# A token's routing weights carried at the end of its gathered row, and a GpSimd program without loops or index copies

## The chip, the cores and the metric

One core of a Trainium2 chip runs one program on five engines: TensorE (PE, matmuls; its weight loads are listed apart as PEld), VectorE (DVE), ScalarE (ACT), GpSimd (POOL) and SyncE (SP, which here only issues DMAs). Each engine works through its own queue in order and waits on semaphores. The metric is the time of one execution on the device, in microseconds.

## What is computed

A linear recurrence over time with a projection, a residual and a layer norm; then a mixture of 8 experts, of which each token takes its best 2, a residual and a second layer norm. 8 x 512 tokens of width 256, hidden width 1024.

```python
x = layernorm(x + scan(tanh(a), b * x) @ w_out.T + b_out)      # (8, 512, 256)
logits = x @ router_w.T                                         # 8 experts
probs = softmax(logits)
top_w, top_i = top_k(probs, 2)
top_w = top_w / sum(top_w)                                      # two weights a token
comb = sum_k top_w[k] * one_hot(top_i[k])
y = gelu(x @ w1[e]) @ w2[e]                                     # for every expert e
x = layernorm(x + sum_e comb[e] * y[e])
```

## The kernel before

*Stages.* First come 16 chunks of 256 tokens: load, scan, projection, first norm, logits. The normed rows are stored twice: as float32 rows of xs_rows (the residual, onto which the experts' results are added later) and, split into a high and a low float16 half, as 1024-byte rows of xh_rows. Then the routing, mostly on VectorE: softmax, the two best experts (oh1, oh2, line 885 ends it), a rank for each of the 8192 (token, expert) pairs, and from it an index table: slots are filled expert by expert in tiles of 256 slots (two columns of 128), each slot holding a token. Two one-hot matrices are multiplied on TensorE (line 600) to bring the token numbers into slot order, and VectorE turns the product into three columns of indices for each tile, idx[:, 0..2] (lines 964 to 976): the token's row in xh_rows, the place of its weight in w_rows, and the row of xs_rows for the result. There is room for 39 tiles; 36 are used with these inputs.

*The weights.* The two weights of a token (lines 948 to 952, already multiplied by the scale uny) are transposed on TensorE (line 604), copied (line 986) and stored by SyncE as a list w_rows (line 381). SyncE's program has this store behind its last loads of w2 (load_w2(4) to load_w2(7), lines 368 to 378). ScalarE squares each loaded matrix (line 652) for the largest element; VectorE takes the maximum (line 931) between the first and the second half of the one-hots, GpSimd carries it across the partitions (line 467), and from it come the scales by which every expert's w1 and w2 are split into float16 halves (split_high on ScalarE, line 735, split_low on VectorE, line 958).

*The tile loop.* The same work for each tile j, spread over the engines with lags (skewed):
- GpSimd, step s: gather(s) fetches 2 x 128 rows of xh_rows into xg; scatter(s - 3) adds 2 x 128 result rows onto xs_rows; gather_w(s - 1) fetches 2 x 128 single weights into wsl. Each of the three first copies its column pair out of idx into a small tile (ix, iy, iw; line 471) and waits for that copy. The steps 6 to 33 are a loop with register addresses, the rest is written out, the last 5 tiles under a condition.
- SyncE: transpose_g(s) transposes the gathered rows (line 389).
- TensorE, step s: up(s - 1), 48 matmuls (lines 619 to 621), then down(s - 2), 48 matmuls (lines 637 to 639).
- ScalarE: gelu (line 745) and copy_y (line 754), which scales each row of the result by its slot's weight wsl.
- VectorE: split (lines 997 and 999), which cuts the gelu's output into two float16 halves; in the first steps split_low of the next experts too.
Buffers of a tile are doubled; g, the gelu's output, is single. After the loop the rows are loaded again, normed and stored.

## Time and profile before

| | |
|---|---|
| median of 3 runs | 639.11 us (637.12 to 640.09) |
| span of the profiled execution | 636.9 us, 2.2 below the median |
| busy: PE, PEld | 481.4 us, 413.1 us |
| busy: DVE, ACT, POOL | 338.5 us, 247.9 us, 375.5 us |

Busy times are means over stages with different limits; the stage is to be looked at, and in it the wait that ends last. An instruction's row gives its start, its duration, the engine, the line, what it writes from what, and in brackets how long the engine sat idle before it and what ended that. A busy TensorE is not TensorE at its peak: matmuls overlap, so their pace is read from their starts. Spans on GpSimd are rough.

### The profile page before, as it was taken

How to read it: one execution, taken by the hardware profiler on the slowest of the kernel's cores; microseconds unless marked ns; L12 is line 12 of the kernel's file. 1: busy time of each engine (PE TensorE's matmuls, PEld its weight loads, DVE VectorE, ACT ScalarE, POOL GpSimd, SP SyncE). 2: the span in 40 equal slices, each digit the busy share in tenths (PEclk: the TensorE clock that was granted, in tenths of full speed). 3: DMA queues.
4: the chain of work that ended last, by engine and by line, in shares of the span. 5: the costliest groups of instructions: out<-in, count | busy, mean ns of one | idle time of the engine just before them, and what ended most of it. 6: DMA issues, size and time to landing. Idle time of an engine off the chain costs nothing.

```text
span 636.9 us, 13405 instructions
## 1 busy us (share of the span) xinstructions
PE 481.4 (76%) x3913; PEld 413.1 (65%) x3914; DVE 338.5 (53%) x617; ACT 247.9 (39%) x387; POOL 375.5 (59%) x387
## 2 busy tenths in 40 slices
PE   2888773141998797998798899999998898998300
PEld 1667663140787586887687787787787786877200
DVE  1899995972798563443353353353453353353063
ACT  2365668731766341422232232232332332332144
POOL 5244434037567776666666666666666667667433
PEclk9987985555999797999999999899999998999755
DMA  4868879302313334334334334334334334334378
GB/s 119 277 217 250 276 253 382 125 2 58 75 19 59 58 56 77 58 67 73 57 62 73 56 66 72 60 66 80 52 65 76 57 66 75 57 68 52 37 235 293
DMA packets 88794, 67.28 MB, mean 106 GB/s; under 512 B 45688, under 2 KB 84416, under 8 KB 88768
## 3 DMA queue, kind: packets, MB, share of 16 engines
q1 hardware_dynamic: 62544, 38.84, 22.1%
q0 software_dynamic: 16128, 18.93, 18.7%
q10 hardware_dynamic: 10096, 9.19, 4.4%
q8 instruction: 14, 0.23, 0.1%
q14 instruction: 12, 0.10, 0.0%
HBM read 35.17 MB, written 22.32 MB: 90 GB/s over the span
## 4 chain that ended last, share of the span: by engine, by line
issue 25%; PE 19%; POOL 18%; DVE 17%; DMA 13%; ACT 2%; SPq 2%; POOLq 2%; ACTq 1%; DVEq 0%
POOL xs_rows L509 5%; POOL wsl L497 5%; DVE wbuf L829 5%; DMA arena<-arena 4%; DMA arena<-xh_rows,ix 4%; POOL arena L482 4%; PE bank L619 3%; PE bank L620 3%; PE bank L621 3%; DMA xs_rows<-arena,iy 3%; DVE arena L790 3%; POOL ix L471 3%; PE bank L639 2%; PE bank L637 2%; PE bank L638 2%
## 5 line engine op out<-in xcount | busy, mean ns | idle before, releaser
L619 PE MATMUL bank<-arena,wbuf 128*128 128x256 f16 x576 | 163.8, 284 | 63.2 <-DMA arena<-arena 62.3
L997 DVE TENSOR_SCALAR arena<-arena,hs 128x512 f16<-128x512 f32 x144 | 71.1, 494 | 226.4 <-ACT arena L745 223.6
L620 PE MATMUL bank<-arena,wbuf 128*128 128x256 f16 x576 | 163.5, 284 | 0.0
L621 PE MATMUL bank<-arena,wbuf 128*128 128x256 f16 x576 | 163.1, 283 | 0.0
L637 PE MATMUL bank<-wbuf,arena 128*128 x576 | 157.0, 273 | 1.0 <-ACT arena L754 1.0
L509 POOL DMA_INDIRECT xs_rows<-arena,iy x72 | 125.3, 1740 | 55.0 <-issue 26.3
L638 PE MATMUL bank<-wbuf,arena 128*128 x576 | 157.0, 273 | 0.0
L639 PE MATMUL bank<-wbuf,arena 128*128 x576 | 157.0, 273 | 0.0
L745 ACT ACTIVATE arena<-bank,unz 128x512 f32<-128x512 f32 x144 | 98.8, 688 | 148.9 <-PE bank L621 148.1
L999 DVE SCALAR_TENSOR_TENSOR arena<-arena,hs 128x512 f16<-128x512 f32 x144 | 108.3, 752 | 5.1
L619 PEld LDWEIGHTS bank<-arena,wbuf 128*128 x576 | 58.5, 102 | 80.3 <-issue 71.3
L482 POOL DMA_INDIRECT arena<-xh_rows,ix x72 | 75.2, 1045 | 44.3 <-POOL ix L471 32.9
L497 POOL DMA_INDIRECT wsl<-w_rows,iw x72 | 73.9, 1027 | 44.2 <-POOL iw L471 22.0
L754 ACT ACTIVATE arena<-bank,wsl 128x256 f32<-128x256 f32 x72 | 30.2, 471 | 149.5 <-PE bank L639 112.1
L621 PEld LDWEIGHTS bank<-arena,wbuf 128*128 x576 | 58.7, 102 | 9.1
L620 PEld LDWEIGHTS bank<-arena,wbuf 128*128 x576 | 58.6, 102 | 8.1
L637 PEld LDWEIGHTS bank<-wbuf,arena 128*128 128x128 f16 x576 | 56.4, 98 | 7.8 <-issue 1.3
L638 PEld LDWEIGHTS bank<-wbuf,arena 128*128 128x128 f16 x576 | 56.4, 98 | 6.6
L639 PEld LDWEIGHTS bank<-wbuf,arena 128*128 128x128 f16 x576 | 56.4, 98 | 6.5
L456 POOL TENSOR_TENSOR wbuf<-wbuf 128x512 f16<-128x512 f32 x16 | 18.9, 1180 | 45.0 <-ACT wbuf L682 45.0
L553 PE MATMUL bank<-wbuf,arena 128*128 128x256 f32 x128 | 39.3, 460 | 5.9 <-DVE arena L790 5.9
L958 DVE SCALAR_TENSOR_TENSOR wbuf<-wbuf,ws 128x2048 f16<-128x2048 f32 x16 | 36.8, 2343 | 1.8 <-ACT wbuf L735 1.8
(147 smaller groups left out, 487.8 us busy)
## 6 DMA issues: line engine op xcount, KB each, us to landing
wbuf<-L_ffn_w SPq DMA_DIRECT2D x16, 1024.0 KB, 6.9
xs_rows<-wbuf ACTq DMA_DIRECT2D x17, 256.0 KB, 5.7
wbuf<-L_attn_x SPq DMA_DIRECT2D x16, 256.0 KB, 4.1
xh_rows<-wbuf ACTq DMA_DIRECT2D x16, 256.0 KB, 6.7
wbuf<-xs_rows SPq DMA_DIRECT2D x8, 512.0 KB, 4.6
out<-wbuf SPq DMA_DIRECT2D x8, 512.0 KB, 3.1
arena<-xh_rows,ix POOLq DMA_INDIRECT x72, 2.9
arena<-arena SPq DMA_TRANSPOSE x72
```

Of the source, the lines that this page charges most:

```text
L482: nc.gpsimd.indirect_dma_start(out=xg[u][:, q, :], out_offset=None, in_=xh_rows, in_offset=bass.IndirectOffsetOnAxis(ap=ix[u][:, q:q + 1], ...
L497: nc.gpsimd.indirect_dma_start(out=wsl[u][:, q:q + 1], out_offset=None, in_=w_rows, in_offset=bass.IndirectOffsetOnAxis(ap=iw[u][:, q:q + ...
L509: nc.gpsimd.indirect_dma_start(out=xs_rows, out_offset=bass.IndirectOffsetOnAxis(ap=iy[u][:, q:q + 1], axis=0), in_=ys[u][:, q, :], in_off ...
L619: pe.matmul(o, w_hi, x_hi, start=(dc == 0), stop=False)
L620: pe.matmul(o, w_hi, x_lo, start=False, stop=False)
L621: last = pe.matmul(o, w_lo, x_hi, start=False, stop=(dc == DC - 1))
L637: pe.matmul(o, hh[u][:, hc, c], w_hi, start=(hc == 0), stop=False)
L638: pe.matmul(o, hh[u][:, hc, c], w_lo, start=False, stop=False)
L639: last = pe.matmul(o, hl[u][:, hc, c], w_hi, start=False, stop=(hc == HC - 1))
L745: act.activation(g[:, q, :], bank[q][:, :], ACT.Gelu, scale=unz[:, 0:1]).then_inc(gelu_done, 1)
L997: dve.tensor_scalar(hi, g[:, q, :], hs[:, 0:1], None, ALU.mult).then_inc(hh_done, 1)
L999: dve.scalar_tensor_tensor(out=lo, in0=g[:, q, :], scalar=hs[:, 0:1], in1=hi, op0=ALU.mult, op1=ALU.subtract).then_inc(h_ready, 1)
```

## The change

A row of xh_rows becomes 258 float32 words: the 1024 bytes of the two halves, then the token's two weights. SyncE stores the weights there with one DMA straight from wab (no transpose, no copy), placed ahead of load_w2(6) and behind a wait for wab_ready. The weights' four VectorE instructions move up, behind line 885, and no longer include the scale. gather fetches 1032 bytes a row; gather_w, its index column and w_rows are gone. VectorE gets pick_weight(s), ahead of split(s - 1) in its step: it waits for the gathered rows and for copy_y(s - 2), which reads the same buffer of wsl, multiplies their two weights by kuny (one is the scale uny, the other 0, by which of the token's two experts the slot stands for) and adds the two products into wsl. GpSimd's program is written out for all tiles, and its DMAs take their indices straight from idx. GpSimd waits once, before its first gather, for the store of the weights.

```diff
...
@@ -98,7 +100,8 @@
     x_c = x.rearrange("b (h k p) d -> (b h) p k d", h=2, p=P)
     out_f = out.rearrange("b (k p) d -> b p k d", p=P)
-    xh_c = xh_rows.rearrange("(c k p) n -> c p k n", k=CT, p=P)
+    xh_c = xh_rows[:, 0:D].rearrange("(c k p) n -> c p k n", k=CT, p=P)
+    xh_w = xh_rows[:, D:D + K].rearrange("(t p) n -> p t n", p=P)
     xs_c = xs_rows[0:N, :].rearrange("(c k p) n -> c p k n", k=CT, p=P)
     xs_f = xs_rows[0:N, :].rearrange("(c k p) n -> c p k n", k=FT, p=P)
     w_c = [w1.rearrange("e (c p) h -> e p c h", p=P), w2.rearrange("e (c p) n -> e p c n", p=P)]
...
@@ -204,7 +208,8 @@
         eq, oh1, oh2 = rt("eq"), rt("oh1"), rt("oh2")
         mx, sm, rs = rt("mx", (P, NT)), rt("sm", (P, NT)), rt("rs", (P, NT))
         p1, p2, k1 = rt("p1", (P, NT)), rt("p2", (P, NT)), rt("k1", (P, NT))
-        wab = rt("wab", (P, K, NT))
+        wab = rt("wab", (P, NT, K))
+        kuny = rt("kuny", (P, NQ, K))
         both = rt("both", (P, E, NT), F16)
         incl, slot = rt("incl", (P, E, NT)), rt("slot", (P, E, NT))
         cnt, nt, endt, base = rt("cnt", (P, E)), rt("nt", (P, E)), rt("endt", (P, E)), rt("base", (P, E))
...
@@ -368,6 +367,9 @@
             load_w2(4)
             sp.wait_ge(add_done, NCH)
             load_w2(5)
+            sp.wait_ge(wab_ready, 1)
+            with nc.allow_non_contiguous_dma(reason="two weights at the end of each row"):
+                sp.dma_start(xh_w, wab[:, :, :]).then_inc(w_stored, 16)
             sp.wait_ge(t2_done, NCH)
             sp.wait_ge(lo_done, NCH)
             for r in range(RING):
@@ -377,16 +379,13 @@
                 sp.wait_ge(xh_stored[r], 16 * (NCH // RING))
             load_w2(7)
-            sp.wait_ge(wabT_ready, 1)
-            sp.dma_start(w_rows.rearrange("(n p) o -> n (p o)", p=P), wabT[:, :]).then_inc(w_stored, 16)
-
             def transpose_g(j, u, half):
                 apart(sp, xg_loaded[u], 32 * (half + 1))
                 if later(j):
                     apart(sp, up_done, 4 * (j - 1))
                 for q in range(SUB):
-                    sp.dma_start_transpose(xgT[u][:, :, q * P:(q + 1) * P], xg[u][:, q, :]
+                    sp.dma_start_transpose(xgT[u][:, :, q * P:(q + 1) * P], xgh[u][:, q, 0:2 * D]
                                            ).then_inc(xgT_ready[u], 16)
             sp.wait_ge(route_ready, 1)
@@ -467,47 +466,25 @@
             nc.gpsimd.partition_all_reduce(sqa[:, :], sqm[:, :], P, bass.bass_isa.ReduceOp.max
                                            ).then_inc(sqa_done, 1)
-            def column(idxs, kind, j, copied):
-                nc.gpsimd.tensor_copy(idxs[:, :], idx[:, kind, bass.ds(j * SUB, SUB)]).then_inc(copied, 1)
-                apart(pool, copied, j + 1)
-
-
             def gather(j, u, half):
                 if later(j):
-                    apart(pool, xg_loaded[u], 32 * half)
-                column(ix[u], 0, j, ix_ready)
-                if later(j):
-                    apart(pool, xgT_ready[u], 32 * half)
+                    pool.wait_ge(xgT_ready[u], 32 * half)
+                    pool.wait_ge(wpair_ready, j - 1)
                 for q in range(SUB):
                     nc.gpsimd.indirect_dma_start(
-                        out=xg[u][:, q, :], out_offset=None, in_=xh_rows,
-                        in_offset=bass.IndirectOffsetOnAxis(ap=ix[u][:, q:q + 1], axis=0)
+                        out=xg[u][:, q, 0:ROW], out_offset=None, in_=xh_rows,
+                        in_offset=bass.IndirectOffsetOnAxis(ap=idx[:, 0, j * SUB + q:j * SUB + q + 1], axis=0)
                         ).then_inc(xg_loaded[u], 16)
-            def gather_w(j, u, half):
-                if isinstance(j, int) and j == 0:
-                    pool.wait_ge(w_stored, 16)
-                if later(j):
-                    apart(pool, wsl_loaded[u], 32 * half)
-                column(iw[u], 1, j, iw_ready)
-                if later(j):
-                    apart(pool, ys_ready, SUB * (j - 1))
+            def scatter(j, u, half):
+                if j >= 1:
+                    pool.wait_ge(y_added, 32 * j)
+                pool.wait_ge(ys_ready, SUB * (j + 1))
                 for q in range(SUB):
                     nc.gpsimd.indirect_dma_start(
-                        out=wsl[u][:, q:q + 1], out_offset=None, in_=w_rows,
-                        in_offset=bass.IndirectOffsetOnAxis(ap=iw[u][:, q:q + 1], axis=0)
-                        ).then_inc(wsl_loaded[u], 16)
-
-
-            def scatter(j, u, half):
-                if not isinstance(j, int) or j >= 1:
-                    apart(pool, y_added, 32 * j)
-                column(iy[u], 2, j, iy_ready)
-                apart(pool, ys_ready, SUB * (j + 1))
-                for q in range(SUB):
-                    nc.gpsimd.indirect_dma_start(
-                        out=xs_rows, out_offset=bass.IndirectOffsetOnAxis(ap=iy[u][:, q:q + 1], axis=0),
+                        out=xs_rows,
+                        out_offset=bass.IndirectOffsetOnAxis(ap=idx[:, 1, j * SUB + q:j * SUB + q + 1], axis=0),
                         in_=ys[u][:, q, :], in_offset=None, compute_op=ALU.add).then_inc(y_added, 16)
             for r in range(RING):
@@ -515,8 +492,9 @@
                 pool.wait_ge(xs_stored[r], 16 * (NCH // RING))
             pool.wait_ge(route_ready, 1)
             pool.wait_ge(dump_ready, 16)
+            pool.wait_ge(w_stored, 16)
             tiles = tiles_used(pool)
-            skewed(pool, NJ, [(0, gather), (3, scatter), (1, gather_w)], last=LAST, there=tiles)
+            skewed(pool, NJ, [(0, gather), (3, scatter)], first=NJ - LAST, last=LAST, there=tiles)
             pool.wait_ge(y_added, tiles * 32)
             pool.sem_inc(all_added, 1)
@@ -600,9 +578,6 @@
                     last = pe.matmul(bank[n % K][:, 0:NQ], row1h[h][:, :, n], col1h[h][:, :, n],
                                      start=(h == 0 and n < K), stop=(h == 1 and n >= NH - K))
             last.then_inc(onehot_used, 1)
-            pe.wait_ge(wab_ready, 1)
-            pe.transpose(bank[2][0:K * NT, 0:P], wab[:, :, :].rearrange("p k t -> p (k t)"), ident[:, :]
-                         ).then_inc(wabT_done, 1)
             def up(j, u, half):
                 e = pe.value_load(expert[0:1, bass.ds(j, 1)], min_val=0, max_val=E - 1)
@@ -687,7 +662,7 @@
                               ).then_inc(xs_stored[u], 16)
                 act.wait_ge(hi_done, c + 1)
                 act.wait_ge(lo_done, c + 1)
-                act.dma_start(xh_c[bass.ds(c, 1)].rearrange("a p k n -> (a p) k n"), xhl[u]
+                act.dma_start(xh_c[bass.ds(c, 1)].rearrange("a p k n -> (a p) k n"), xhw[u]
                               ).then_inc(xh_stored[u], 16)
             def copy_xsT(c, r, quarter):
@@ -747,7 +722,7 @@
             def copy_y(j, u, half):
                 act.wait_ge(down_done, j + 1)
-                act.wait_ge(wsl_loaded[u], 32 * (half + 1))
+                act.wait_ge(wsl_ready, j + 1)
                 if later(j):
                     act.wait_ge(y_added, 32 * (j - 1))
                 for q in range(SUB):
@@ -883,6 +858,11 @@
             link(dve.tensor_reduce(k1[:, :], eq[:, :, :], AX.X, ALU.max))
             link(dve.tensor_tensor(oh2[:, :, :], rev[:, :, :], over_e(k1), ALU.is_equal))
             dve.tensor_tensor(te(both), oh1[:, :, :], oh2[:, :, :], ALU.add).then_inc(both_ready, 1)
+
+            link(dve.tensor_tensor(sm[:, :], p1[:, :], p2[:, :], ALU.add))
+            link(dve.reciprocal(rs[:, :], sm[:, :]))
+            dve.tensor_tensor(wab[:, :, 0], p1[:, :], rs[:, :], ALU.mult)
+            dve.tensor_tensor(wab[:, :, 1], p2[:, :], rs[:, :], ALU.mult).then_inc(wab_ready, 1)
             dve.wait_ge(rank_done, 1)
             link(dve.tensor_tensor_scan(out=incl[:, :, :].rearrange("p e t -> p (e t)"),
@@ -945,12 +925,6 @@
                                      in1=pow2[:, 1:2], op0=ALU.mult, op1=ALU.mult).then_inc(scales_ready, 1)
-            link(dve.tensor_tensor(sm[:, :], p1[:, :], p2[:, :], ALU.add))
-            link(dve.reciprocal(rs[:, :], sm[:, :]))
-            link(dve.tensor_scalar(rs[:, :], rs[:, :], uny[:, 0:1], None, ALU.mult))
-            dve.tensor_tensor(wab[:, 0, :], p1[:, :], rs[:, :], ALU.mult)
-            dve.tensor_tensor(wab[:, 1, :], p2[:, :], rs[:, :], ALU.mult).then_inc(wab_ready, 1)
-
             def split_low(e):
                 for m in range(2):
@@ -962,7 +936,8 @@
             dve.wait_ge(onehot_used, 1)
             link(dve.tensor_copy(v0[:, :], bank[0][:, 0:NQ]))
-            dve.tensor_scalar(vk[:, :], bank[1][:, 0:NQ], 0.0, float(N), ALU.not_equal, ALU.mult)
+            dve.tensor_scalar(kuny[:, :, 1], bank[1][:, 0:NQ], 0.0, uny[:, 0:1], ALU.not_equal, ALU.mult)
+            dve.tensor_scalar(kuny[:, :, 0], bank[1][:, 0:NQ], 0.0, uny[:, 0:1], ALU.is_equal, ALU.mult)
             link(dve.tensor_tensor(vs[:, :], bank[1][:, 0:NQ], v0[:, :], ALU.add))
             dve.tensor_scalar(vneg[:, :], vs[:, :], 0.0, float(N // 2), ALU.is_lt, ALU.mult)
             dve.scalar_tensor_tensor(out=v0[:, :], in0=vs[:, :], scalar=0.0, in1=dump[:, :],
@@ -972,8 +947,7 @@
             link(dve.tensor_tensor(va[:, :], va[:, :], vneg[:, :], ALU.add))
             link(dve.tensor_scalar(tok[:, :], va[:, :], -1.0, 0.0, ALU.add, ALU.max))
             dve.tensor_copy(idx[:, 0, :], tok[:, :])
-            dve.tensor_tensor(idx[:, 1, :], tok[:, :], vk[:, :], ALU.add)
-            dve.tensor_tensor(idx[:, 2, :], tok[:, :], v0[:, :], ALU.add).then_inc(route_ready, 1)
+            dve.tensor_tensor(idx[:, 1, :], tok[:, :], v0[:, :], ALU.add).then_inc(route_ready, 1)
             link(dve.tensor_tensor(past[:, :, :], iota_j[0:1, :, :],
@@ -982,10 +956,16 @@
             dve.tensor_scalar(expert[:, 0:NJ], expf[:, :], float(E - 1), None, ALU.min).then_inc(tables_ready, 1)
-            dve.wait_ge(wabT_done, 1)
-            dve.tensor_copy(wabT[:, :], bank[2][0:K * NT, 0:P]).then_inc(wabT_ready, 1)
-
             split_low(0)
+
+            def pick_weight(j, u, half):
+                apart(dve, xg_loaded[u], 32 * (half + 1))
+                if later(j):
+                    apart(dve, ys_ready, SUB * (j - 1))
+                dve.tensor_tensor(wpair[u][:, :, :], xg[u][:, :, D:D + K],
+                                  kuny[:, bass.ds(j * SUB, SUB), :], ALU.mult).then_inc(wpair_ready, 1)
+                apart(dve, wpair_ready, j + 1)
+                dve.tensor_reduce(wsl[u][:, :], wpair[u][:, :, :], AX.X, ALU.add).then_inc(wsl_ready, 1)
             def split(j, u, half):
                 if later(j):
@@ -999,7 +979,7 @@
                     dve.scalar_tensor_tensor(out=lo, in0=g[:, q, :], scalar=hs[:, 0:1], in1=hi,
                                              op0=ALU.mult, op1=ALU.subtract).then_inc(h_ready, 1)
-            skewed(dve, NJ, [(1, split), (None, lambda s: split_low(s + 1))], first=E - 1,
+            skewed(dve, NJ, [(0, pick_weight), (1, split), (None, lambda s: split_low(s + 1))], first=E - 1,
                    last=LAST, there=tiles_used(dve))
             def f_statistics(c, u, half):
...
```

## Rows read from the trace of the kernel before

**Rows 1.** Two stretches: length, busy us by engine, clock, DMA share, GB/s.
```profile
106.00:110.00 4.00, 0.00 (x0) 0.00 (x0) 3.73 (x9) 3.82 (x5) 0.00 (x0) 0.50 1.09 385
...
157.40:595.20 437.80, 395.84 (x3456) 342.08 (x3456) 204.99 (x300) 150.78 (x226) 297.71 (x313) 0.96 0.37 63
```

**Rows 2.** The chain of waits that ended last, 238 to 300 us, by line.
```profile
by line: issue 46.9%; POOL xs_rows L509 12.6%; POOL wsl L497 10.4%; POOL arena L482 8.6%; DMA arena<-arena 4.7%; DMA arena<-xh_rows,ix 4.4%; POOL iy L471 2.8%; DMA xs_rows<-arena,iy 2.5%; SPq L389 1.9%; POOL iw L471 1.9%; POOL ix L471 1.6%;
```

**Rows 3.** TensorE's waits, whole span: us in total, times, longest.
```profile
PE bank L619 <- DMA arena<-arena: 62.3, 27, 22.3
```

**Rows 4.** Instructions in order of time, GpSimd, 266 to 279: start, duration, what.
```profile
266.75 0.19 POOL L471 COPY ix<-idx 128x2 uint32 x1
267.86 0.98 POOL L482 DMA_INDIRECT arena<-xh_rows,ix  x1 [0.92 <-POOL ix L471]
...
270.15 0.51 POOL L471 COPY iy<-idx 128x2 uint32 x1
271.69 1.75 POOL L509 DMA_INDIRECT xs_rows<-arena,iy  x1 [1.02 <-issue]
...
274.76 0.77 POOL L471 COPY iw<-idx 128x2 uint32 x1
...
278.79 0.19 POOL L471 COPY ix<-idx 128x2 uint32 x1
```

**Rows 5.** The same for TensorE: first matmuls of tiles and of one down.
```profile
171.06 0.27 PE L637 MATMUL bank<-wbuf,arena 128*128 x1
...
327.00 0.27 PE L619 MATMUL bank<-arena,wbuf 128*128 128x256 f16 x1
...
337.48 0.27 PE L619 MATMUL bank<-arena,wbuf 128*128 128x256 f16 x1
```

**Rows 6.** The same for all engines, from the routing to the first gather.
```profile
111.45 1.28 DVE L885 TENSOR_TENSOR both<-oh 128x256 f16<-128x256 f32 x1
...
119.64 1.91 ACT L652 ACTIVATE wbuf<-wbuf 128x2048 bf16<-128x2048 f32 x1
...
124.70 0.16 DVE L931 TENSOR_REDUCE sqm<-sq 128x2 f32<-128x16 f32 x1
...
130.97 0.18 DVE L948 TENSOR_TENSOR sm<-p 128x32 f32<-128x32 f32 x1
...
131.97 0.18 DVE L952 TENSOR_TENSOR wab<-p,rs 128x32 f32<-128x32 f32 x1
...
138.25 9.29 POOL L471 COPY ix<-idx 128x2 uint32<-128x2 uint32 x1 [11.79 <-issue]
138.38 9.12 DVE L958 SCALAR_TENSOR_TENSOR wbuf<-wbuf,ws 128x2048 f16<-128x2048 f32 x4
...
148.54 1.30 POOL L482 DMA_INDIRECT arena<-xh_rows,ix  x1 [1.00 <-POOL ix L471]
```

**Rows 7.** The same for ScalarE and GpSimd, at the end of the loop.
```profile
595.46 0.84 ACT L754 ACTIVATE arena<-bank,wsl 128x256 f32<-128x256 f32 x2 [5.61 <-PE bank L639]
...
596.70 0.19 POOL L471 COPY iy<-idx 128x2 uint32<-128x2 uint32 x1 [2.48 <-DMA xs_rows<-arena,iy]
```

**Rows 8.** The same for VectorE and ScalarE, while weights are split.
```profile
181.33 0.48 DVE L997 TENSOR_SCALAR arena<-arena,hs 128x512 f16<-128x512 f32 x1
...
182.33 3.88 ACT L735 ACTIVATE wbuf<-wbuf,ws 128x2048 f16<-128x2048 f32 x2
...
186.14 4.61 DVE L958 SCALAR_TENSOR_TENSOR wbuf<-wbuf,ws 128x2048 f16<-128x2048 f32 x2
```

**Rows 9.** DMA issues, whole span: count, KB each, median us to landing.
```profile
w_rows<-wabT SPq DMA_DIRECT2D x1, 32.0 KB, 1.8
```

**Rows 10.** SyncE's issues in order of time: its last four loads.
```profile
98.86 13.69 SPq L345 DMA_DIRECT2D wbuf<-L_ffn_w  x4
```

**Rows 11.** DMA queues, 154.2 to 155.1, then 4.5 to 5.0: packets, MB, share.
```profile
q1 hardware_dynamic: 508, 0.13, 64.5%
...
q10 hardware_dynamic: 213, 0.00, 24.2%
```

33 lines of the change are left out of this document (15 added, 18 removed).

## The prediction

> **What bounds the kernel now.** I read the page first, then the span cut into stretches, then the chain of waits, then single steps of GpSimd and TensorE. The tile loop, from the first matmul of an expert to the last, is 437.8 us of the 636.9 [rows 1]; what follows it, from 595.2, is 41.7. Inside the loop the chain that ended last runs for nearly half through "issue" and for most of the rest through GpSimd lines: the scatter, the gather of weights, the gather of rows and the index copies [rows 2]. TensorE stands nowhere in that list; it is seen waiting, 62.3 us in all, for the transposes that follow a gather [rows 3].
>
> One GpSimd step shows why. From one copy of the index column ix to the next are 12.04 us (266.75 to 278.79), and in them GpSimd is never kept waiting by another engine: copy of ix with its wait 1.11, two gathers 2.29, copy of iy 1.54, two scatters 3.07, then 4.03 for the copy of iw and the two gathers of weights [rows 4]. TensorE, where nothing holds it, goes from the first matmul of one tile to that of the next in 10.48 us (327.00 to 337.48) [rows 5]. GpSimd's step is the longer by 1.56, so GpSimd sets the pace and TensorE waits out the rest. 36 tiles ran: 437.8 / 36 is 12.16.
>
> **The change, part by part.**
>
> *GpSimd's step.* Gone are the three copies and the two gathers of weights: 1.11 + 1.54 + 4.03 = 6.68 of 12.04. Left are 5.36. Even if the waits now charged to the copies of ix and iy (2.65 together) were paid under another name, 8.0 would be left, still under 10.48. So TensorE is late next, and the step falls to its 10.48: 36 x 10.48 = 377.3.
>
> At the start TensorE is still on its lower clock (granted 0.50 ahead of the loop, 0.96 in it [rows 1]): the two up-stages before the first down took 13.66 (157.40 to 171.06) where one full tile, as many matmuls, takes 10.48 [rows 5], 3.2 more.
>
> *VectorE's two new instructions.* A multiply and a reduction over four elements a partition: like the small operations of the routing, 0.18 each [rows 6], with a wait between them some 0.5 a tile. What counts is where they stand and for what they wait: pick_weight(s) is ahead of split(s - 1) in VectorE's queue and waits not for its gather alone but for ys_ready, copy_y(s - 2), since wsl has two buffers. That copy follows down(s - 2), which TensorE does after up(s - 1). So the split of tile s - 1, until now free to begin with the first gelu, begins only when the down of the tile before is over. Behind it wait ScalarE's next gelu (one buffer) and TensorE's down(s - 1). From the end of one down: copy_y 0.84 [rows 7], the two new instructions 0.5, the first pair of the split 1.2 (a quarter of 4.81 [rows 8]), hand-overs, an estimate, 0.4: 2.9. In that time TensorE has up(s) to do, half of 10.48, 5.24. Cover left: 2.3 us. Later pairs come every 1.2, TensorE wants one every 1.31. So in the plain part of the loop the wait costs 0; if the cover were gone, each us beyond would be paid in every tile.
>
> In the first steps it is not free. There VectorE does split_low(s + 1) behind the split, ScalarE's split_high(s + 2) waits for that, and copy_y(s - 1) stands behind split_high in ScalarE's queue. With the new wait this closes into a ring: pick_weight 0.5, split 4.81, split_low 4.61, the second split_high 1.94 (half of 3.88) [rows 8], copy_y 0.84, hand-overs 0.4: 13.1 a step, 2.6 over TensorE's 10.48. The ring holds for the steps 2 to 6, at most: 5 x 2.6 = 13. Bounds: 0, if a link has slack that I do not see, and 18 for seven steps. The loop: 377.3 + 3.2 + 13 = 393.5.
>
> *The store of the weights.* Before, TensorE transposed them and 64 pieces of 512 bytes went out in 1.8 us [rows 9]; now 4096 pieces of 8 bytes go out, each to the end of its row. SyncE issues this store, and two loads of w2 that stood ahead of it (the last two of the four issued between 98.86 and 112.55 [rows 10]) now stand behind it, in its program and in its queue. For them wait ScalarE's last two squares, for these VectorE's maximum (line 931), and behind that VectorE's second half of the one-hots, hence the index columns and the whole loop. When: the last routing operation ends at 112.73; the weights took 130.97 to 132.15 [rows 6], less one multiply some 0.9, so they are ready at 113.7 (what VectorE has queued behind them moves by less than that, and is made to wait longer at line 931). The trace has no store of 8-byte pieces. From below: 508 pieces of the transposes in 0.9 us, 1.8 ns each, 7.3 us in all [rows 11]; from above: the 64 pieces in 1.8 us, 28 ns each, 115 us [rows 9]; nearest by size: 213 pieces of the 4-byte loads of a and b in 0.5 us, beside other loads, 2.35 ns each, 9.6 us [rows 11]. I take 10 us behind 1.8 of latency: 125.5. Then two loads of 1.05 MB at 385 GB/s [rows 1], 2.7 each: 130.9; then a square, 1.91: 132.8, where line 931 ran at 124.70 [rows 6]. That is 8.1 later, and 1 us more for each further us of the store.
>
> The Trainium skill speaks against this edit: "DMA: Bandwidth & Descriptors" (Rules for kernel authors) says that a last dimension that isn't contiguous becomes one descriptor for each element, and advises to make it contiguous. Its section Bandwidth (measured) gives about 10.5 ns a packet; an estimate from it is 43 us for this store, and the sum would be 33 higher. The trace's 4-byte pieces at 2.35 ns do not bear that price out; no run here shows it for a write to HBM.
>
> *GpSimd's start.* Its first copy ran from 138.25 for 9.29, and ended at 147.54, where VectorE's four long splits ended too (138.38 + 9.12 = 147.50) [rows 6]. The first gather came at 148.54 [rows 6], 10.3 after 138.25, and TensorE's first matmul at 157.40 [rows 1]. Now the first instruction is a gather, and only two of the four splits can stand in its way: the third is queued behind the wait for this very gather. I take 4.6 instead of 10.3, a gain of 5.7 (bounds 0, if the first instruction pays what the copy paid, and 10.3). TensorE starts at 157.4 + 8.1 - 5.7 = 159.8.
>
> *The rest.* GpSimd's new wait for the store is over (125.5) long before the indices are written; if the store were dear, line 931 would already have waited for more. The transpose on TensorE, its copy and the small changes to the columns lie beside waits: 0. Rows 1032 instead of 1024 bytes apart, in 16 stores and the gathers: under 1% more bytes, 0. At the end the last copy of iy waited until 596.70 for a scatter to land, 2.48 us [rows 7], and took 1.1 with its wait as in [rows 4]; ScalarE had been done at 596.30. The scatter should start at 596.5 instead of 597.8: 41.7 becomes 40.4.
>
> *Sum.* 159.8 + 393.5 + 40.4 = 593.7 of span. The profiled span is 2.2 below the median 639.11; with that, **596 us**.
>
> **The rivals.**
> 1. *The store costs some four times what small loads do* (9.5 ns a piece, 39 us). For it: a write to HBM is not a read, and none of this kind is in the trace. Against: [rows 11]. All moves by 29: 625. By the 10.5 ns of the Trainium skill's page "DMA: Bandwidth & Descriptors" (Bandwidth, measured) it would be 629, an estimate.
> 2. *Slower: the same place, dearer still.* The gain of the loop is eaten once the store takes 53 us (596 + 43 = 639), that is from 13 ns a piece on; at 20 ns it takes 82 and the kernel 668. For it: the upper bound of 28 ns; against: that bound is nearly all latency of one short store.
> 3. *VectorE's new wait paces the whole loop*: the way from down over copy_y, pick_weight and the first split pair takes over 5.24. For it: at the end of copy_y GpSimd's scatter starts too, beside the splits; the copy of iy, 0.19 when nothing is beside it [rows 7], took 0.51 in [rows 4]; the cover is 2.3. Against: the pieces of the way are measured alone and short. At 1 us beyond the cover, in the 29 tiles after the ring: 596 + 29 = 625.
> 4. *GpSimd's step does not shrink*, because what is charged to copies and weights is waiting that the other DMAs inherit, all 6.68 of it. Against: [rows 4] show these instructions back to back. The time stays near 639.
>
> **How the numbers follow.** Forecast 0.70, rival 1 0.10, rival 2 0.07, rival 3 0.07, rival 4 0.06. The forecast's own ends: with the store at 7.3 us (-2.7), no wait of the first gather (-4.6) and no ring (-13), 575.7; with the store at 19 (+9), no gain at the start (+5.7) and the ring at 18 (+5), 616. Rivals 1 and 3 end at 625. So 575 to 627, which leaves out rivals 2 and 4 and little else. About 0.5% (3.2 us) is what a measurement can tell from no change; faster takes the forecast and rivals 1 and 3, 0.87; same rival 4, 0.06; slower rival 2, 0.07.
>
> **What would show it.** Right: starts of tiles 10.5 apart after the first seven, some 13 apart in those; TensorE's wait for transposes down from 62.3 to a few us; GpSimd waiting for ScalarE's copies; VectorE waiting for copy_y before each multiply; the first matmul near 160. Wrong: VectorE idle at line 931 until far past 133 (the store); TensorE's down waiting for the split in the plain part (rival 3); a GpSimd step still near 12 with no wait in it (rival 4).

## The result, and the profile after

The changed kernel takes 588.16 us (median of 4 runs, 587.66 to 588.43) where the kernel before, on the same chip, takes 638.25 (637.12 to 640.09): a ratio of 0.9235, 95% interval 0.9191 to 0.928. The forecast was 596, with 575 to 627 around it. The profiled execution has a span of 585.9.

The page after, busy time by engine, and the shares of the chain that ended last:

```profile
PE 470.8 (80%) x3912; PEld 413.0 (70%) x3913; DVE 344.5 (59%) x687; ACT 248.5 (42%) x387; POOL 269.0 (46%) x207
...
PE 59%; DVE 23%; issue 6%; DMA 6%; ACT 3%; ACTq 1%; POOL 1%; SPq 1%; DVEq 0%; POOLq 0%
```

GpSimd is down to 1% of the chain, and TensorE carries 59%; in the stretch of the loop before that was read, "issue" and GpSimd's lines had some 85% of it [rows 2]. The span of after cut into stretches (columns as in [rows 1]: length, busy time of TensorE, its weight loads, VectorE, ScalarE and GpSimd, granted clock, DMA share, GB/s): tile loop and end.

```profile
154.20:544.50 390.30, 382.85 (x3456) 339.22 (x3456) 212.05 (x371) 151.23 (x226) 200.90 (x138) 0.99 0.43 70
544.50:585.90 41.40, 0.03 (x1) 0.00 (x0) 16.13 (x80) 17.05 (x35) 12.89 (x10) 0.55 0.72 212
```

The loop fell from 437.8 to 390.3 [rows 1], 47.5 of the 51.0 that the span lost; the start gave 3.2 (the first matmul is at 154.2 instead of 157.4), the end 0.3. The waits of after (engine and line, what was waited for: us in total, times, longest):

```profile
DVE wpair L965 <- ACT arena L729: 157.0, 33, 5.3
POOL xs_rows L485 <- ACT arena L729: 150.3, 33, 14.4
ACT arena L720 <- DVE arena L979: 120.8, 131, 2.3
...
PE bank L594 <- DMA arena<-arena: 14.9, 1, 14.9
...
PE bank L612 <- DVE arena L979: 5.3, 3, 2.5
```

TensorE's 27 waits for transposes, 62.3 us [rows 3], have become one, and that one lies before the first tile. Now GpSimd's scatter (L485) and VectorE's multiply (L965) wait for ScalarE's copy of the second layer (L729, copy_y). ScalarE's gelu (L720) waits for the split (L979) 131 times, but TensorE's down (L612) only 3 times: the new wait of VectorE (for copy_y, ahead of the pick) is there in every tile, and it is nearly always covered.

One step of the plain loop: GpSimd, ScalarE and VectorE of after, each in order of time (start, duration, what, idle time before it and what ended it):

```profile
340.74 1.88 POOL L485 DMA_INDIRECT xs_rows<-arena,idx  x1 [3.98 <-ACT arena L729]
342.92 1.66 POOL L485 DMA_INDIRECT xs_rows<-arena,idx  x1 [0.30 <-issue]
344.88 1.02 POOL L474 DMA_INDIRECT arena<-xh_rows,idx  x1 [0.30 <-issue]
346.21 0.98 POOL L474 DMA_INDIRECT arena<-xh_rows,idx  x1 [0.30 <-issue]
351.21 1.73 POOL L485 DMA_INDIRECT xs_rows<-arena,idx  x1 [4.02 <-ACT arena L729]
...
349.56 0.84 ACT L729 ACTIVATE arena<-bank,wsl 128x256 f32<-128x256 f32 x2 [3.18 <-PE bank L614]
352.49 0.69 ACT L720 ACTIVATE arena<-bank,unz 128x512 f32<-128x512 f32 x1 [2.09 <-DVE arena L979]
...
350.65 0.16 DVE L965 TENSOR_TENSOR wpair<-arena,kuny 128x4 f32<-128x4 f32 x1 [5.05 <-ACT arena L729]
...
351.17 0.49 DVE L977 TENSOR_SCALAR arena<-arena,hs 128x512 f16<-128x512 f32 x1
351.70 0.75 DVE L979 SCALAR_TENSOR_TENSOR arena<-arena,hs 128x512 f16<-128x512 f32 x1
```

From scatter to scatter are 10.47 us (340.74 to 351.21), TensorE's own step [rows 5]; GpSimd works 6.45 of them (340.74 to 347.19), where it had no pause in 12.04 [rows 4], and then waits 4.02.

The start of after, ScalarE, VectorE and GpSimd in order of time, and the store's row in the table of DMA issues (count, KB, median us from issue to landing):

```profile
109.79 1.28 DVE L860 TENSOR_TENSOR both<-oh 128x256 f16<-128x256 f32 x1
...
123.97 1.92 ACT L627 ACTIVATE wbuf<-wbuf 128x2048 bf16<-128x2048 f32 x1 [8.18 <-DMA wbuf<-L_ffn_w]
127.12 1.92 ACT L627 ACTIVATE wbuf<-wbuf 128x2048 bf16<-128x2048 f32 x1 [1.14 <-DMA wbuf<-L_ffn_w]
...
129.16 0.17 DVE L911 TENSOR_REDUCE sqm<-sq 128x2 f32<-128x16 f32 x1 [6.04 <-ACT wbuf L627]
...
142.71 4.59 DVE L932 SCALAR_TENSOR_TENSOR wbuf<-wbuf,ws 128x2048 f16<-128x2048 f32 x2
...
143.71 2.50 POOL L474 DMA_INDIRECT arena<-xh_rows,idx  x1 [12.78 <-issue]
146.51 1.62 POOL L474 DMA_INDIRECT arena<-xh_rows,idx  x1 [0.30 <-issue]
```

```profile
xh_rows<-wab SPq DMA_DIRECT2D x1, 32.0 KB, 8.7
```

The row of `both` is where each token's two experts are known and the work on the index table begins. Over all kernels run here it stands between 108.82 and 111.45, ahead of all that they change but the length of the rows, and the kernel before has the latest; so the starts below are compared as the time from that row to the first matmul: 45.95 before (111.45 to 157.40), 44.42 after (109.79 to 154.21).

### The profile page after: what moved, and what is told of

Its sections match the earlier page's. It is cut to its first block, busy times and chain, and to the rows that moved or that the text cites. A ratio compares the mean times of both kernels' runs of the same rounds, so it can differ in the third digit from the quotient of the medians.

```text
span 585.9 us, 13006 instructions
## 1 busy us (share of the span) xinstructions
PE 470.8 (80%) x3912; PEld 413.0 (70%) x3913; DVE 344.5 (59%) x687; ACT 248.5 (42%) x387; POOL 269.0 (46%) x207
## 4 chain that ended last, share of the span: by engine, by line
PE 59%; DVE 23%; issue 6%; DMA 6%; ACT 3%; ACTq 1%; POOL 1%; SPq 1%; DVEq 0%; POOLq 0%
PE bank L612 10%; PE bank L614 10%; PE bank L613 10%; PE bank L594 9%; PE bank L595 9%; PE bank L596 9%; DVE wbuf L804 5%; DVE wbuf L932 3%; DVE arena L765 3%; DMA wbuf<-L_ffn_w 2%; DVE stats L781 2%; DVE arena L979 2%; DVE fstats L990 2%; DVE arena L977 1%; DMA wbuf<-L_attn_b_out 1%
## 5 line engine op out<-in xcount | busy, mean ns | idle before, releaser
L485 POOL DMA_INDIRECT xs_rows<-arena,idx x72 | 126.2, 1752 | 170.4 <-ACT arena L729 150.3
L594 PE MATMUL bank<-arena,wbuf 128*128 128x256 f16 x576 | 158.2, 275 | 16.1 <-DMA arena<-arena 14.9
L612 PE MATMUL bank<-wbuf,arena 128*128 x576 | 157.8, 274 | 6.3 <-DVE arena L979 5.3
L595 PE MATMUL bank<-arena,wbuf 128*128 128x256 f16 x576 | 158.2, 275 | 0.0
L596 PE MATMUL bank<-arena,wbuf 128*128 128x256 f16 x576 | 158.2, 275 | 0.0
L720 ACT ACTIVATE arena<-bank,unz 128x512 f32<-128x512 f32 x144 | 98.8, 688 | 136.0 <-DVE arena L979 120.8
L979 DVE SCALAR_TENSOR_TENSOR arena<-arena,hs 128x512 f16<-128x512 f32 x144 | 108.9, 756 | 5.1
L474 POOL DMA_INDIRECT arena<-xh_rows,idx x72 | 83.9, 1165 | 38.5 <-issue 33.8
L965 DVE TENSOR_TENSOR wpair<-arena,kuny 128x4 f32<-128x4 f32 x36 | 5.9, 163 | 159.8 <-ACT arena L729 157.0
L977 DVE TENSOR_SCALAR arena<-arena,hs 128x512 f16<-128x512 f32 x144 | 73.2, 509 | 4.7 <-ACT arena L720 3.5
L594 PEld LDWEIGHTS bank<-arena,wbuf 128*128 x576 | 56.8, 99 | 24.2 <-issue 16.9
L729 ACT ACTIVATE arena<-bank,wsl 128x256 f32<-128x256 f32 x72 | 30.2, 470 | 99.6 <-PE bank L614 99.6
L612 PEld LDWEIGHTS bank<-wbuf,arena 128*128 128x128 f16 x576 | 56.6, 98 | 14.4 <-issue 7.6
L596 PEld LDWEIGHTS bank<-arena,wbuf 128*128 x576 | 56.8, 99 | 7.0
L595 PEld LDWEIGHTS bank<-arena,wbuf 128*128 x576 | 56.8, 99 | 6.8
L531 PE MATMUL bank<-wbuf,arena 128*128 128x256 f32 x128 | 41.2, 479 | 5.6 <-DVE arena L765 5.5
L710 ACT ACTIVATE wbuf<-wbuf,ws 128x2048 f16<-128x2048 f32 x16 | 31.7, 2000 | 17.3 <-DVE wbuf L932 12.9
```

What stands on the lines that cost most here:

```text
L474: nc.gpsimd.indirect_dma_start(out=xg[u][:, q, 0:ROW], out_offset=None, in_=xh_rows, in_offset=bass.IndirectOffsetOnAxis(ap=idx[:, 0, j * ...
L485: nc.gpsimd.indirect_dma_start(out=xs_rows, out_offset=bass.IndirectOffsetOnAxis(ap=idx[:, 1, j * SUB + q:j * SUB + q + 1], axis=0), in_=y ...
L531: last = pe.matmul(bank[2 + u][:, k * D:(k + 1) * D], y[u][:, dc, k * P:(k + 1) * P], woT[:, dc, :], start=(dc == 0), stop=(dc == DC - 1))
L594: pe.matmul(o, w_hi, x_hi, start=(dc == 0), stop=False)
L595: pe.matmul(o, w_hi, x_lo, start=False, stop=False)
L596: last = pe.matmul(o, w_lo, x_hi, start=False, stop=(dc == DC - 1))
```

## The experiments

The theory: GpSimd's step was the limit, the change takes it under TensorE's; then TensorE sets the pace, less what the store of the weights costs at the start and what VectorE's new wait costs in the first tiles. Against it stand: that only one half of the change brings the gain, that the written-out program does, that the store is free or very dear, and that the new wait costs nothing or costs in every tile. Ratios are to the kernel before on the same chip.

**1. GpSimd's half alone** (the kernel before, its loop written out and index columns read in place; the weights are still gathered one by one):

```diff
-                column(ix[u], 0, j, ix_ready)
...
-                        in_offset=bass.IndirectOffsetOnAxis(ap=ix[u][:, q:q + 1], axis=0)
+                        in_offset=bass.IndirectOffsetOnAxis(ap=idx[:, 0, j * SUB + q:j * SUB + q + 1], axis=0)
...
-            skewed(pool, NJ, [(0, gather), (3, scatter), (1, gather_w)], last=LAST, there=tiles)
+            skewed(pool, NJ, [(0, gather), (3, scatter), (1, gather_w)], first=NJ - LAST, last=LAST, there=tiles)
```

> The kernel before with only GpSimd's half of the change: its program is written out and its DMAs take their indices straight from the table; the list of weights, its store and its gather stay as they were. Theory (GpSimd's own instructions set the loop's pace): the three copies with their waits are 4.35 of the 12.04 us step, 7.7 stay, under TensorE's 10.48, so this half alone brings the loop to 381 to 386 us, without the late loads and without the ring of the first tiles: a span near 577, median near 579, that is 9 us less than the changed kernel. Rival 1 (both halves are needed, because the gathers of weights still stand between the scatter and the next gather): a step of 11 to 12, 615 to 639. Rival 2 (the weights' half is what counts): no gain, 639.

Measured: 581.71 us, 0.9136 (0.9109 to 0.9164): a lower ratio than that of the whole change, and the two intervals do not meet. GpSimd in a plain step, in order of time:

```profile
345.89 1.62 POOL L497 DMA_INDIRECT xs_rows<-arena,idx  x1 [1.69 <-ACT arena L743]
...
349.75 1.23 POOL L486 DMA_INDIRECT wsl<-w_rows,idx  x1 [0.30 <-issue]
...
356.37 1.62 POOL L497 DMA_INDIRECT xs_rows<-arena,idx  x1 [1.60 <-ACT arena L743]
```

10.48 from scatter to scatter, with 1.60 of waiting: without the copies, GpSimd carries the gathers of weights too and is still faster than TensorE. The loop takes 384.6.

**2. The weights' half alone** (the changed kernel with the register loop and the copies of ix and iy put back; only the gathers of weights are gone):

```diff
+                column(ix[u], 0, j, ix_ready)
...
+                column(iy[u], 1, j, iy_ready)
...
-            skewed(pool, NJ, [(0, gather), (3, scatter)], first=NJ - LAST, last=LAST, there=tiles)
+            skewed(pool, NJ, [(0, gather), (3, scatter)], last=LAST, there=tiles)
```

> The changed kernel, but GpSimd keeps its loop with register addresses and copies the index columns of the two remaining DMAs first; only the gathers of weights are gone. Theory: a GpSimd step of 12.04 - 4.03 = 8.0, under 10.48, so the loop is as in the changed kernel. At the start the first copy is held while VectorE's two splits run, 4.6 us, then a wait of 1.0 follows: the first matmul 2 to 3 us later, 590 to 592 in all. Rival 1 (the first copy costs its 9.3 us whatever VectorE does): the first matmul 6 to 7 us later, 595. Rival 2 (the written-out program is what counts): a step of 11 or more, 610 and above.

Measured: 586.76, 0.9221 (0.9195 to 0.9248), the ratio of the whole change within the intervals. GpSimd's scatters start 10.47 apart there as well, after waits of 2.68 and 2.84 for copy_y. So either half brings GpSimd under TensorE's step, and the second half, whichever it is, finds nothing left to gain in the loop: the two gains do not add.

**3. The program written out, and nothing else** (the kernel before, with the last line of the diff of 1 alone):

> The kernel before with only its GpSimd register loop written out as plain instructions; the column copies and the weight gathers stay. It tells how much of GpSimd's step of 12.04 us belongs to the loop. Theory that copies, weight gather and the waits behind them make nearly all of the step: the step falls to 11.6 to 11.9 us, still over TensorE's 10.48, and the kernel takes 620 to 632 us. Rival, that the loop's own instructions make the excess: the step falls under 10.48 and the kernel comes to about 585 us. Third, that the loop costs nothing: 637 us.

Measured: 637.13, 0.998 (0.9955 to 1.0006). GpSimd in order of time:

```profile
276.74 0.19 POOL L471 COPY ix<-idx 128x2 uint32<-128x2 uint32 x1
...
288.80 0.46 POOL L471 COPY ix<-idx 128x2 uint32<-128x2 uint32 x1
```

12.06 from one copy of ix to the next, as with the loop [rows 4]. The expectation of 620 to 632 was wrong: the loop's own instructions cost nothing that can be seen, and the excess lies in what experiments 1 and 2 each took a part of, the copies and the gathers of weights.

**4. The store behind the loads** (the changed kernel, its store of the weights moved behind SyncE's last loads of w2):

```diff
             load_w2(5)
-            sp.wait_ge(wab_ready, 1)
-            with nc.allow_non_contiguous_dma(reason="two weights at the end of each row"):
-                sp.dma_start(xh_w, wab[:, :, :]).then_inc(w_stored, 16)
...
             load_w2(7)
+            sp.wait_ge(wab_ready, 1)
+            with nc.allow_non_contiguous_dma(reason="two weights at the end of each row"):
+                sp.dma_start(xh_w, wab[:, :, :]).then_inc(w_stored, 16)
```

> The changed kernel with one edit: SyncE issues the store of the weights after the last two loads of w2 and not ahead of them. Theory (the store delays the loads, these the squares, these the maximum): VectorE's idle 6.0 us at the maximum go, all after it comes 6 us earlier: 582. Rival (the routing waits for something else by then, or the store now ends too late for GpSimd's first gather): 586 to 590.

Measured: 580.25, 0.9112 (0.9077 to 0.9146). The first matmul comes at 147.66, 38.26 after `both` where the changed kernel has 44.42: the store's place costs 6.2 us there. Two things go into it: SyncE waits for the weights before it issues the store, and the two loads behind it come later by that wait, and then they stand behind the store itself. SyncE's issues in order of time, of the changed kernel (store, two loads):

```profile
111.85 0.38 SPq L372 DMA_DIRECT2D xh_rows<-wab  x1
112.47 2.51 SPq L344 DMA_DIRECT2D wbuf<-L_ffn_w  x2
```

and of this kernel (the two loads):

```profile
108.20 2.60 SPq L344 DMA_DIRECT2D wbuf<-L_ffn_w  x2
```

That is 2.7 after `both` there and 1.2 ahead of it here, so the loads go out 3.9 earlier. ScalarE's last square:

```profile
118.39 1.91 ACT L627 ACTIVATE wbuf<-wbuf 128x2048 bf16<-128x2048 f32 x1 [0.90 <-DMA wbuf<-L_ffn_w]
```

It ran at 127.12 in the changed kernel. The loop is as long as before the move, 389.8.

**5. The store twice** (the changed kernel with the same 4096 pieces of 8 bytes stored a second time, right behind the first, to columns that nothing uses; the rows that are gathered become 8 bytes longer):

```diff
+                sp.dma_start(xh_w2, wab[:, :, :]).then_inc(w_stored2, 16)
```

> The changed kernel with the store of the weights done twice, the second time to two more words behind each row (rows of 260 words, the gather still takes 258): 4096 more 8-byte pieces ahead of the two loads. Theory (the store's price is its pieces, 8.7 us from issue to landing less some 1.8 of latency): VectorE's idle at the maximum grows from 6.0 to about 13, 595 in all. Rival (the price is one latency and the late issue of the loads): 588 to 590.

Measured: 592.62, 0.9309 (0.9249 to 0.937). ScalarE waits longer for the loads behind the two stores, whose median time to landing is 10.0:

```profile
127.34 1.91 ACT L631 ACTIVATE wbuf<-wbuf 128x2048 bf16<-128x2048 f32 x1 [12.47 <-DMA wbuf<-L_ffn_w]
```

The first matmul comes 49.85 after `both` (108.87 to 158.72), 5.4 later than with one store: some 1.3 ns a piece. Expected was 7. With the 6.2 of experiment 4 the store and its place are priced from both sides, at 5 to 6 us; since kernels that start as the changed one does take 43.1 to 44.8 for this stretch (experiments 6 and 8 to 10), both prices are good to about 1 us. The rivals that asked 39 and more for it are out.

**6. The pick behind the split** (the changed kernel; VectorE's pick of the weights comes after the split of the same tile, one step later):

```diff
-            skewed(dve, NJ, [(0, pick_weight), (1, split), (None, lambda s: split_low(s + 1))], first=E - 1,
+            skewed(dve, NJ, [(1, split), (1, pick_weight), (None, lambda s: split_low(s + 1))], first=E - 1,
```

> The changed kernel with one edit: VectorE picks a tile's weight behind that tile's split and not ahead of the split of the tile before. Theory (with the wait for copy_y ahead of the split, VectorE and ScalarE form a ring in the first tiles): TensorE's gaps in the first seven tiles, some 9 us with the lower clock that follows them, go; VectorE no longer idles 4.8 us a tile ahead of the multiply, which changes nothing in the plain part: 579 to 581. Rival (VectorE's and ScalarE's sheer load sets the first tiles): 586 to 588. If the wait cost something in the plain part too, less than 577.

Measured: 582.11, 0.9152 (0.911 to 0.9195), somewhat above the expectation. The ring's gaps at TensorE are gone, but two new ones stand in the tiles before (2.66 us at 175.12, where a transpose is waited for, and 0.95 at 197.42). GpSimd in order of time shows whence the first comes:

```profile
163.77 2.93 POOL L474 DMA_INDIRECT arena<-xh_rows,idx  x1 [12.56 <-DVE wpair L965]
```

A gather into a buffer must wait until the pick has read it; the pick one step later holds the third gather for 12.56 us. So it was the pick's place ahead of the split that made the ring, and this order trades it for another hold.

**7. Store and order mended** (experiment 4's store, and the pick in the same step as before, but behind the split of the tile before):

```diff
-            skewed(dve, NJ, [(0, pick_weight), (1, split), (None, lambda s: split_low(s + 1))], first=E - 1,
+            skewed(dve, NJ, [(1, split), (0, pick_weight), (None, lambda s: split_low(s + 1))], first=E - 1,
```

> The changed kernel with two edits of order: SyncE's store of the weights behind the last loads (as in e3), and on VectorE split(s - 1) first, then pick_weight(s), so that the wait for copy_y(s - 2) no longer holds the split, and a tile's buffer is still given back in the step in which it was gathered (in e4 the third gather waited for that). Theory: the first matmul near 148 as in e3, the loop near 382 to 384 with hardly a gap in the first tiles, the end as before: a span near 573, median near 575, ratio to the kernel before 0.903. Rival (VectorE's load, 9.9 us a step, sets the first tiles): as e3, 0.910. The two gains of e3 and e4 overlap instead of adding: 0.907 or more.

Measured: 571.36 us, 0.8966 (0.8909 to 0.9023), the fastest kernel here. The loop takes 381.5, and TensorE has only two gaps in it of over 0.1 us, both of which every kernel here has: 0.9 ahead of the second tile and 1.0 ahead of the last down. The pick's first operation in the first tiles, VectorE in order of time, of the changed kernel:

```profile
187.54 0.16 DVE L965 TENSOR_TENSOR wpair<-arena,kuny 128x4 f32<-128x4 f32 x1 [2.91 <-ACT arena L729]
...
200.36 0.16 DVE L965 TENSOR_TENSOR wpair<-arena,kuny 128x4 f32<-128x4 f32 x1 [2.91 <-ACT arena L729]
...
213.66 0.16 DVE L965 TENSOR_TENSOR wpair<-arena,kuny 128x4 f32<-128x4 f32 x1 [2.91 <-ACT arena L729]
```

and of this kernel:

```profile
187.97 0.16 DVE L965 TENSOR_TENSOR wpair<-arena,kuny 128x4 f32<-128x4 f32 x1 [0.41 <-ACT arena L729]
...
198.44 0.16 DVE L965 TENSOR_TENSOR wpair<-arena,kuny 128x4 f32<-128x4 f32 x1 [0.41 <-ACT arena L729]
...
208.93 0.16 DVE L965 TENSOR_TENSOR wpair<-arena,kuny 128x4 f32<-128x4 f32 x1 [0.40 <-ACT arena L729]
```

Steps of 12.8 and 13.3 there, 10.5 here; the wait of 2.91 with the whole split behind it has become one of 0.41 with the split done.

**8 to 10. How long may the pick be?** Work is added ahead of the pick in the 26 tiles of VectorE's register loop; it writes a scratch tile that nothing reads. Experiment 8 adds one copy of 128x1024, experiment 9 three of them, experiment 10 one reduction:

```diff
+                if not isinstance(j, int):
+                    dve.tensor_reduce(pad[:, :], ident[:, :].unsqueeze(1).to_broadcast([P, 28, P]), AX.X, ALU.add)
```

> The changed kernel with an idle VectorE operation of about 1.1 us between the wait and the multiply of pick_weight, for the 26 tiles of the loop with register addresses (not in the first eight). Theory: the way from one down's end to the next down's first operand is 3.0 us and TensorE has 5.24 of other work in that time, about 2.1 of cover, so 1.1 more cost nothing: 588. Rival (the wait paces the loop already, TensorE's even steps are its own): 26 x 1.1 = 29 more, 617.

> The same with three such operations, about 3.3 us a tile. Theory: 2.1 are covered, 1.2 are paid in each of the 26 tiles, some 30 us: 615 to 622. Rival (VectorE's wait has no hold on TensorE at all, its split being early enough): 588.

> The changed kernel with one more VectorE operation ahead of each pick in the 26 tiles of the register loop: a reduction of 128x3584 elements into a scratch tile that nothing reads, so that the change's chain from the second layer's copy to the down products grows by one operation. In the changed kernel the way from the copy's end to the pick's end took about 3.0 us with 2.07 us left over before the down products wanted it; the operation is estimated at about 3.9 us (one element of a partition in about 1.04 ns, as in the single-lane reductions of the profile). Theory that the new wait has a cover and costs from its end on: each of the 26 steps grows by about 3.9 - 2.1 = 1.8 us, about +45 us, 632 us (if the operation is 3.3 us, 620). Rival, that the operation only fills VectorE's idle time and nothing is held up: 588 us.

Measured: the copies were shorter than estimated, 0.61 to 0.69 us for one and 1.83 for three. With one, 584.49 (0.9177, 0.9109 to 0.9245): no cost that can be seen. With three, 589.46 (0.9253, 0.9177 to 0.9329) and a loop of 394.3 against 389.2 with one: some 0.2 a tile. TensorE's down does not wait for the split in these tiles; a gap of 0.17 stands ahead of the up of every second tile, put down to issue, and what it waits for is not shown. The 3.3 us that the expectation spoke of were not tried by it. With the reduction, 629.39 (0.987, 0.9847 to 0.9893), VectorE in order of time:

```profile
340.87 3.89 DVE L967 TENSOR_REDUCE pad<-ident 128x28 f32<-128x3584 f32 x1 [2.90 <-ACT arena L730]
344.68 0.15 DVE L968 TENSOR_TENSOR wpair<-arena,kuny 128x4 f32<-128x4 f32 x1
...
353.14 3.89 DVE L967 TENSOR_REDUCE pad<-ident 128x28 f32<-128x3584 f32 x1 [2.96 <-ACT arena L730]
```

The loop is 434.7, 44.4 longer than the changed kernel's; over 26 tiles that is 1.71 a tile, so of 3.89 us 2.18 were hidden. So 0.7 us more in the pick are free, 1.8 cost some 0.2 a tile, and of 3.9 what lies beyond some 2.2 is paid in every tile: near what the prediction said of the cover (2.3), and what its third rival would have cost.

**11. The gather between the splits** (experiment 1 with one wait more: VectorE holds the splits of the second expert back until the first gather has landed):

```diff
+            def split_next(s):
+                if s == 0:
+                    apart(dve, xg_loaded[0], 32)
+                split_low(s + 1)
```

> The index-in-place kernel (the kernel before with GpSimd's half alone: 581.71 us, its first gather 9.59 us long beside VectorE's four weight splits) with one wait more: VectorE holds the splits of the second expert back until the first gather has landed. Theory that GpSimd's first gather was kept from starting by the unbroken row of four splits: it gets in after two of them, the first product comes 4 to 7 us earlier, and the kernel takes about 575 to 578 us (0.904 to 0.909). Rival, that the gather's length there is its own and not the splits': the first product stays at about 154.5 and the time at 581 to 582 us.

Measured: 575.98, 0.9039 (0.9012 to 0.9065). VectorE and GpSimd in order of time, of experiment 1:

```profile
136.36 9.12 DVE L947 SCALAR_TENSOR_TENSOR wbuf<-wbuf,ws 128x2048 f16<-128x2048 f32 x4
...
137.06 9.59 POOL L474 DMA_INDIRECT arena<-xh_rows,idx  x1 [12.59 <-issue]
```

and of this kernel:

```profile
136.36 4.59 DVE L947 SCALAR_TENSOR_TENSOR wbuf<-wbuf,ws 128x2048 f16<-128x2048 f32 x2
145.15 4.62 DVE L947 SCALAR_TENSOR_TENSOR wbuf<-wbuf,ws 128x2048 f16<-128x2048 f32 x2 [4.20 <-DMA arena<-xh_rows,idx]
...
137.07 5.06 POOL L474 DMA_INDIRECT arena<-xh_rows,idx  x1 [12.58 <-issue]
```

The gather ends some 1.2 us after the row of splits that it met, be it four or two, and the first matmul comes 5.1 earlier (149.44 against 154.51). So here the splits hold GpSimd's first instruction, and a wait of VectorE for the gather takes half of that hold away. The changed kernel has such a wait too, but it is not shown that it is what frees the gather there: in experiment 6, which does not have it ahead of the third split, the gather is as short.

## Why the prediction was right, and where its terms were off

**The bound: right.** GpSimd's step went from 12.04 to under TensorE's 10.48, and its scatters start 10.47 apart, as TensorE lets them. What was left of GpSimd's work is 6.45, between the 5.36 and the 8.0 that the prediction gave. Rival 4 (waits that others inherit) is out by these rows alone. What the prediction did not see is that each half alone would do (experiments 1 and 2). Its own numbers had it: 12.04 less 4.03 is 8.0, and without the three copies GpSimd would have been under 10.48 as well.

**The store: mechanism right, size too high.** It stands ahead of two loads, for these ScalarE's squares wait, for these VectorE's maximum; that chain is in the rows of the start. Taken were 11.8 us to landing, measured 8.7, under even the lower bound, which had 7.3 + 1.8 = 9.1. The maximum came 19.37 after `both` (109.79 to 129.16), predicted were 21.35 (111.45 to 132.8). Where the store's time goes the prediction had otherwise. DMA queues of after, 112.7 to 116.1 and 116.1 to 120.6 (packets, MB, share of 16 engines):

```profile
q1 hardware_dynamic: 4124, 0.05, 64.1%
...
q1 hardware_dynamic: 359, 0.37, 75.7%
```

4096 packets of the first stretch are the pieces: they are through in 3.4 us, 0.8 ns each. In the second, until the store has landed (111.85 + 8.7 is 120.6), the loads behind it move 0.37 MB in 4.5 us, 82 GB/s where 385 were taken; why so little stays open. The price in the Trainium skill, "DMA: Bandwidth & Descriptors" (Bandwidth, measured), is 10.5 ns a packet; an estimate from it is 43 us for this store, and the trace does not bear this out for pieces of 8 bytes (8.7 us for 4096 of them, latency included). Its rule, that a last dimension that isn't contiguous is cut into one descriptor for each element, is not put to the test here: the two weights of a piece lie side by side, and the trace has one packet of 8 bytes for each pair.

**The first gather: right in direction, too small, and for a reason that is not shown.** From the start of GpSimd's first instruction to the first matmul were 19.15 us before (138.25 to 157.40, [rows 1, 6]) and are 10.50 (143.71 to 154.21), a gain of 8.65 where 5.7 was taken. The step that failed: that the gather waits for both splits ahead of it, and is spared the other two because the third is queued behind the wait for it. Its row of 2.50 ends 1.2 after the first of the two (142.71 and half of 4.59 is 145.0), and in experiment 6, where four splits run in a row without that wait, it is as short (2.51). So the gain of this term is in part luck; what lets the gather in after one split there, and not in the kernel before, stays open. About 1 us is given back ahead of it: the gather starts 1.0 after the splits, where the copy of ix had started with them [rows 6]. Together: 1.66 from the earlier `both`, 2.0 from the store, 2.95 from the gather, less 1.0, are the 5.6 between 159.8 and 154.2. The 1.66 are luck: they lie ahead of what was changed.

**The ring: mechanism right, 13 against 8.** The pick's steps are 12.82 and 13.30, and the next is 12.83, where 13.1 was worked out. But the loop is only 9.8 over what was taken without it (390.3 - 377.3 - 3.2), and of these TensorE lost some 8 by the ring: its downs start 13.18, 12.94 and 12.83 apart in three steps and 10.6 and 10.9 in the two around them. Some 0.4 more went to the first two up-stages (14.1 us where 13.66 was taken), and 1.0 to the wait ahead of the last down. The step that failed is the count: five steps at 13 were taken, and TensorE was held in three. But for the 0.9 ahead of the second tile, its first gap comes as late as the down at 202.6. Two stretches of after there, columns as above:

```profile
199.80:202.50 2.70, 0.24 (x3) 0.00 (x0) 1.64 (x5) 0.42 (x2) 1.48 (x1) 1.00 0.27 52
202.50:209.40 6.90, 6.84 (x48) 5.40 (x49) 6.79 (x8) 3.62 (x5) 5.94 (x4) 0.75 0.41 57
```

TensorE is idle for nearly all of the first; in the second its granted clock is 0.75 (about half of the stretch on the lower of its two levels, 1.2 and 2.4 GHz), and one down takes 6.8 us instead of half a step, 5.24. The lower clock adds hardly anything to the loop, since the ring sets the step. ScalarE in order of time, the second split_high and the copy_y that the next pick waits for:

```profile
210.79 2.00 ACT L710 ACTIVATE wbuf<-wbuf,ws 128x2048 f16<-128x2048 f32 x1 [0.26 <-DVE wbuf L932]
212.70 0.82 ACT L729 ACTIVATE arena<-bank,wsl 128x256 f32<-128x256 f32 x2
```

The copy comes straight behind split_high, 3 us after that slow down is over; what TensorE loses to the clock it waits less ahead of its next down (0.6, where the waits in the steps beside it are 2.5 and 2.1). That the ring is VectorE's order and not the pick's work, experiment 7 shows: with the same operations its loop is 381.5, 1 us above 377.3 + 3.2, and that is the wait ahead of the last down.

**The cover in the plain loop: right.** From the start of copy_y, which the end of the down releases, to the end of the first split pair (349.56 to 352.45) are 2.9 us, as predicted; experiment 10 gives 2.2 us of cover where 2.3 was worked out. Rival 3 does not occur in this kernel, and experiment 10 shows what it would have been.

**The end: the 1.3 us did not come.** 41.4 against the 40.4 of the prediction. The step that failed: that without the copy of iy the last scatter could start with the end of ScalarE's work. GpSimd in order of time, after:

```profile
546.47 1.55 POOL L485 DMA_INDIRECT xs_rows<-arena,idx  x1 [3.32 <-DMA xs_rows<-arena,idx]
```

The last scatter waits 3.32 for the one before it to land, where the copy had waited 2.48 [rows 7]; the copy's time was taken up by that wait. The stretch behind the loop takes 40.2 to 41.8 over all kernels run here, so a difference of 0.3 tells nothing.

**Sum.** 5.6 less at the start, 3.2 less in the loop, 1.0 more at the end: 593.7 becomes 585.9. No term had the wrong sign; 1.7 of the 7.8 are the luck of the earlier `both`, and the first gather's part rests on a reason that is not shown.

**What the change is worth.** Its two halves buy the same gain in the loop. GpSimd's half alone gives 0.9136; the weights' half, as it is placed, adds a store ahead of the loads (5 to 6 us) and the ring (8), has a shorter hold of the first gather and fewer of GpSimd's gathers beside the splits, and comes out at 0.9235: the whole change is slower than GpSimd's half of it. Placed as in experiment 7 it beats GpSimd's half even where that has its first gather freed (0.8966 against 0.9039).

## What to carry to other kernels

When one engine sets the pace and another stands 1.5 us behind it, the first cut that clears this margin takes the whole gain: price each half of a change against the next limit, and a second half by what it costs elsewhere. A new wait is priced by what is queued behind it: the same two operations of 0.16 us cost some 8 us ahead of the split and nothing behind it. A small store is cheap by its bytes, and dear by the loads that stand behind it in the queue, which also wait until its data are there, so it goes last.

## What the runs showed of the hardware

- 4096 pieces of 8 bytes stored to HBM took 8.7 us from issue to landing, though their packets were through in 3.4; until the landing, the loads queued behind them moved at 82 GB/s. A second such store delayed what follows by 5.4 us, about 1.3 ns a piece. That is less than the smallest price for a piece in the rows of before (1.8 ns, [rows 11]).
- GpSimd's first DMA issue can be held by VectorE's long two-input operations: by four in a row for 9.59 us and by two for 5.06 (experiment 11), and a copy of two elements for 9.29 [rows 6]. The Trainium skill, "SBUF — State Buffer" (SBUF: two separate sides), says that the one that comes second is blocked for the whole instruction of the other; the ends of these rows agree, some 1.2 us after the splits' end for a gather, right with it for the copy. But by that rule GpSimd would come in after the first of several splits. It did so in the changed kernel (2.50), and in experiment 6 with four splits in a row (2.51 for the gather that starts at 142.26, beside 9.12 of splits from 141.27); it did not in the kernel before, in experiment 1 and in experiment 11. And the copy that was held for 9.29 was not second: its row starts 0.1 us ahead of the splits [rows 6]. What tells these cases apart stays open.
- A register loop on GpSimd costs no more than the same instructions written out: 637.13 us against 638.0 (a ratio of 0.9955 to 1.0006), one step 12.06 us against 12.04.
